# A decoder layer on one core: root scaling on ScalarE, a reordered gated network, filter work spread over the projection, and feed-forward weights loaded during the attention

### Which function is being tuned?

```python
x = _layernorm(x + _L0_attn_ref(x, ...))     # projection, long convolution, gated network
x = _layernorm(x + _L0_xattn_ref(x, ctx))    # causal self-attention plus cross-attention
x = _layernorm(x + _L0_ffn_ref(x, ...))      # feed-forward network of rank 64

# _L0_attn_ref: D = 256, S = 16, K = 3, FF = 672
z = rmsnorm(u, pre_norm_w) @ in_proj_w.T                 # 768 channels
z_pre = depthwise_causal_conv(z, short_w, K=3) + short_b
x2, x1, v = split(z_pre, 3)
h = sum(residues * exp(log_poles * t))                   # filter of each channel
xv = x1 * v
y = (long_conv(xv, h) + xv * D_skip) * x2
y = y @ out_proj_w.T + u
zm = rmsnorm(y, post_norm_w)
return y + gelu(zm @ l1_w.T) * (zm @ l2_w.T) @ l3_w.T

# _L0_ffn_ref
P = x @ U1;  H = gelu(P @ V1 + b1);  Q = H @ U2;  return Q @ V2 + b2
```

### Which lines change?

It has three parts.

In the projection, the scaling of the tokens by the root goes from VectorE to ScalarE. The middle tap of one of the six tiles (the fifth, `SIDE`) is made by ScalarE into a tile of its own and added by GpSimd, so VectorE does 11 taps a sequence in place of 12, that tile's last tap behind the two transposes. The making of the filter tables is spread over steps 0 to 3, their 32 strided loads over steps 5 to 15, about three a step, and the first sequence is loaded ahead of the weights.

```diff
...
+    SIDE = 4
+    DONE = [1, 2, 3, 4, 6, 5]
...
+            for b in range(B):
+                if b + 2 < B:
+                    load(b + 2, b % 2)
+                if b == 4:
+                    store_filters()
+                if b == 5:
+                    sp.wait_ge(f.filt_out, 16 * KT)
+                if b >= 5:
+                    place_filters(3 * (b - 5), min(C, 3 * (b - 4)))
+                store(b, b % 2)
...
+            def norm(b, par):
+                act.wait_ge(rstd_set, b + 1)
+                for q in range(QT):
+                    act.activation(xn[par][:, q, :], xin[par][:, q, :], ACT.Copy, scale=rstd[par][:, q:q + 1]).then_inc(normed, 1)
...
+                    if k == SIDE:
+                        wait(act, side_added, b - 1)
+                        act.activation(side[par][:], ps_z[ct][:], ACT.Copy, scale=tap[:, ct, 1:2]).then_inc(side_set, 1)
+                    if k == 1 and not last:
+                        norm(b + 1, 1 - par)
...
-                if isinstance(b, int) and b == 0:
-                    exponents()
+                if isinstance(b, int) and b < 3:
+                    exponents(b)
...
+                pool.wait_ge(side_set, b + 1)
+                ct = ORDER[SIDE]
+                pool.tensor_tensor(zc[par][:, ct, 1:T], zc[par][:, ct, 1:T], side[par][:, 0:T - 1], ALU.add).then_inc(side_added, 1)
+                if isinstance(b, int) and b < 4:
+                    prepare_filters(b)
...
-                    wait(pe, tap0_done, CT * (b - 1) + k + 1)
+                    wait(pe, tap0_done, CT * (b - 1) + DONE[k])
...
-            def norm(b, par):
-                dve.wait_ge(rstd_set, b + 1)
-                for q in range(QT):
-                    dve.tensor_scalar(xn[par][:, q, :], xin[par][:, q, :], rstd[par][:, q:q + 1], None,
-                                      ALU.mult).then_inc(normed, 1)
...
-                if not last:
-                    norm(b + 1, 1 - par)
...
+                direct = [k for k in range(CT) if k != SIDE]
+                for n, k in enumerate(direct):
+                    ct = ORDER[k]
                     dve.wait_ge(tap2_done, CT * b + k + 1)
                     dve.scalar_tensor_tensor(zc[par][:, ct, 1:T], ps_z[ct][:, 0:T - 1], tap[:, ct, 1:2],
                                              zc[par][:, ct, 1:T], ALU.mult, ALU.add).then_inc(tap1_done, 1)
-                    dve.wait_ge(tap1_done, CT * b + k + 1)
-                    dve.scalar_tensor_tensor(zc[par][:, ct, 2:T], ps_z[ct][:, 0:T - 2], tap[:, ct, 0:1],
-                                             zc[par][:, ct, 2:T], ALU.mult, ALU.add).then_inc(tap0_done, 1)
+                    dve.wait_ge(tap1_done, len(direct) * b + n + 1)
+                    tap0(ct)
                     if k == 3 and not last:
                         low(b + 1, 1 - par)
-                    if k >= 4:
-                        chunk(k - 4)
-                if isinstance(b, int) and b == 2:
+                chunk(0)
+                chunk(1)
+                dve.wait_ge(side_added, b + 1)
+                tap0(ORDER[SIDE])
+                if isinstance(b, int) and b == 3:
...
```

```diff
...
+            def norm(b):
+                act.wait_ge(rstd_set, b + 1)
+                for q in range(QT):
+                    act.activation(yn[:, q, :], y1[:, q, :], ACT.Copy, scale=rstd[:, q:q + 1]).then_inc(normed, 1)
+
             y2_split(0)
             squares(0)
+            norm(0)
             high(0, 0)
             y2_split(1)
 
             def step(b, par):
                 for k in range(FT):
+                    if k == 2 and not is_last(b):
+                        norm(b + 1)
                     act.wait_ge(fed, FT * b + k + 1)
                     wait(act, prod_done, FT * b + k - 1)
                     act.activation(gl[k % 2][:], ps_g[k % 2][0:FM, :], ACT.Gelu_apprx_tanh).then_inc(gelu_done, 1)
...
                         product_high(b, par, k - 1)
                         if is_last(b):
                             early_high(k - 1)
-                    if k == 2 and not is_last(b):
+                    if k == 1 and not is_last(b):
                         squares(b + 1)
                     if k == 4 and not is_last(b):
                         high(b + 1, 1 - par)
+                    if k == 4 and not (isinstance(b, int) and b + 2 >= B):
+                        y2_split(b + 2)
                 product_high(b, par, FT - 1)
-                if not (isinstance(b, int) and b + 2 >= B):
-                    y2_split(b + 2)
             over(act, B, step)
...
-                    if k == 1 and not is_last(b):
+                    if k == 0 and not is_last(b):
                         root(b + 1)
                     if k == 2 and not is_last(b):
                         residual(b + 1, 1 - par)
                     if k == 3 and not (isinstance(b, int) and b == 0):
                         ln_root(b - 1)
-                if not (isinstance(b, int) and b + 2 >= B):
-                    y2_rest(b + 2)
+                    if k == 4 and not (isinstance(b, int) and b + 2 >= B):
+                        y2_rest(b + 2)
             over(pool, B, step)
...
-                wait(pe, r_set, b - 1)
+                wait(pe, r_set, b - 2)
...
-                pe.wait_ge(y1_set, b + 2) if not is_last(b) else None
+                pe.wait_ge(y1_set, B if isinstance(b, int) and b + 3 > B else b + 3)
...
+                    if k == 0 and not is_last(b):
+                        out_product(b + 1)
                     if k == 1 and not (isinstance(b, int) and b == 0):
                         down(b - 1, 1 - par)
-                    if k == 2 and not is_last(b):
-                        out_product(b + 1)
-                    if k == 4 and not is_last(b):
+                    if k == 3 and not is_last(b):
                         turn(b + 1)
...
+                wait(dve, normed, QT * b)
                 dve.tensor_tensor(y1[:], ps_o[:], xin[:], ALU.add).then_inc(y1_set, 1)
-
-            def norm(b):
-                dve.wait_ge(rstd_set, b + 1)
-                for q in range(QT):
-                    dve.tensor_scalar(yn[:, q, :], y1[:, q, :], rstd[:, q:q + 1], None, ALU.mult).then_inc(normed, 1)
...
+                    if k == 0 and not is_last(b):
+                        add_x(b + 1)
                     if k == 1 and not (isinstance(b, int) and b == 0):
                         add_mlp(b - 1, 1 - par)
-                    if k == 2 and not is_last(b):
-                        add_x(b + 1)
-                    if k == 3 and not is_last(b):
-                        norm(b + 1)
+                    if k == 2 and not (isinstance(b, int) and b + 2 >= B):
+                        prepare(b + 2)
                     if k == 4 and not is_last(b):
                         low(b + 1, 1 - par)
-                if not (isinstance(b, int) and b + 2 >= B):
-                    prepare(b + 2)
...
```

```diff
...
+class FeedWeights:
+
+
+    RANK, HID = 64, 1024
+
+    def __init__(self, nc, ctx):
+        self.n = Names(nc, ctx, "fw")
+        self.par_loaded, self.w_high, self.w_low, self.zeroed, self.x2_stored = (
+            self.n.sem(s) for s in ("par_loaded", "w_high", "w_low", "zeroed", "x2_stored"))
+        self.x_loaded = [self.n.sem(f"x_loaded{i}") for i in range(2)]
...
+            def load_feed():
+                sp.wait_ge(weighed, NU * (B - 1))
+                raw_u1, raw_v1, raw_v2 = fw.raw_u1, fw.raw_v1, fw.raw_v2
+                for dst, src in ((raw_u1[:, :, 0, :], w_u1), (raw_u1[:, :, 1, :], w_u1), (raw_v1[0:P // 2, :], w_v1),
+                                 (raw_v1[P // 2:P, :], w_v1), (raw_v2[0:P // 2, :], w_v2), (raw_v2[P // 2:P, :], w_v2),
+                                 (fw.raw_u2[:], w_u2), (fw.bias1[:], b1),
+                                 (fw.bias2[:], bass.AP(b2.tensor, 0, [[0, P], [1, D]])), (fw.ident[:], c_ident_f)):
+                    sp.dma_start(dst, src).then_inc(fw.par_loaded, 16)
+
             def step(b, par):
+                if is_last(b):
+                    load_feed()
...
+            for i in range(2):
+                sp.dma_start(fw.xin[i][:], x2_d[i:i + 1].rearrange("o p q d -> (o p) q d")).then_inc(fw.x_loaded[i], 16)
             sp.wait_ge(x2_set, QT * B)
             sp.dma_start(x2_d[B - 1], r[:]).then_inc(x2_stored, 16)
-            sp.wait_ge(x2_stored, 16 * B)
...
+            def feed_high(k):
+                act.wait_ge(fw.par_loaded, 160)
+                hi, raw = ((fw.u1[0], fw.raw_u1[:].rearrange("p k a r -> p k (a r)")), (fw.v1[0], fw.raw_v1[:]), (fw.v2[0], fw.raw_v2[:]))[k]
+                act.activation(hi[:], raw, ACT.Copy).then_inc(fw.w_high, 1)
...
+                    if is_last(b) and u in FEED_SLOTS:
+                        feed_high(FEED_SLOTS.index(u))
...
+            def feed_low(k):
+                dve.wait_ge(fw.w_high, k + 1)
+                if k == 0:
```

(152 more changed lines are left out.)

### Where does the old version spend its time?

How to read it: one execution, slowest core, us unless ns; L and a number is a source line. 1 busy time by engine, 2 the same in 40 slices (tenths; PEclk the granted TensorE clock), 3 DMA queues, 4 the chain that set the end, 5 groups by cost and what they waited for, 6 DMA issues and landing times. The chain is left out here.

```text
span 2470.5 us, 43737 instructions
## 1 busy us (share of the span) xinstructions
PE 2109.8 (85%) x13056; PEld 1445.7 (59%) x13056; DVE 1622.0 (66%) x2908; ACT 1083.7 (44%) x2100; POOL 855.9 (35%) x1260
## 2 busy tenths in 40 slices
PE   6775968898898885799998998999989899974998
PEld 4554857777777774455555555555555556532554
DVE  7897445555555552777776786767867678733776
ACT  4453223223232321355555554555545555552554
POOL 3232624434344442133333333333333333331222
PEclk9998979999999996999999999999999999996999
DMA  3333011111111114334244242433424424201222
GB/s 103 125 122 120 23 68 35 61 67 58 53 59 68 43 60 103 75 74 104 68 86 93 80 95 70 84 93 73 102 64 90 93 73 103 44 18 63 85 85 68
DMA packets 104522, 188.35 MB, mean 76 GB/s; under 512 B 27800, under 2 KB 77848, under 8 KB 98184
## 3 DMA queue, kind: packets, MB, share of 16 engines
q1 hardware_dynamic: 104328, 185.97, 27.9%
HBM read 110.07 MB, written 58.79 MB: 68 GB/s over the span
## 5 line engine op out<-in xcount | busy, mean ns | idle before, releaser
L1589 DVE TENSOR_REDUCE at_mneg<-at_ps_s 128x1 f32<-128x384 f32 (+3 forms) x704 | 436.9, 636 | 93.0 <-PE at_ps_s L1253 91.0
L1378 ACT ACTIVATE at_pt<-at_ps_w 128x512 f32<-128x512 f32 x640 | 373.8, 597 | 266.0 <-PE at_ps_w L1264 261.6
L1459 POOL TENSOR_SCALAR_AFFINE_SELECT at_pt<-at_pt 128x256 f32<-128x256 f32 (+1 forms) x640 | 232.1, 367 | 586.2 <-ACT at_pt L1378 581.6
L1252 PE MATMUL at_ps_s<-at_ks,at_qs 96*128 96x128 bf16 (+3 forms) x1024 | 263.9, 310 | 21.3 <-DMA at_ks<-parts_d 12.5
L1264 PE MATMUL at_ps_w<-at_qs,at_ks 97*128 97x512 bf16 (+3 forms) x1024 | 245.8, 302 | 20.2 <-issue 16.6
L1252 PEld LDWEIGHTS at_ps_s<-at_ks,at_qs 96*128 96x128 bf16 x1024 | 85.3, 100 | 213.0 <-issue 98.8
L796 POOL TENSOR_TENSOR ml_m_lo<-ml_m,ml_m_hi 112x512 fp32r<-112x512 f32 x96 | 125.9, 1319 | 234.4 <-ACT ml_m_hi L732 234.4
L1279 PE MATMUL at_ps_o<-at_pt,at_val 128*32 128x512 f32 (+3 forms) x2048 | 177.6, 442 | 4.2 <-POOL at_pt L1459 4.1
L1253 PE MATMUL at_ps_s<-at_mask,at_ident 128*128 128x128 bf16 (+2 forms) x704 | 174.5, 248 | 0.0
L1415 POOL TENSOR_TENSOR at_parts<-at_rest,at_parts 128x512 bf16<-128x512 f32 x64 | 75.0, 1171 | 211.1 <-ACT at_parts L1364 211.1
L743 ACT ACTIVATE ml_gl<-ml_ps_g 112x512 f32<-112x512 f32 x96 | 55.3, 591 | 204.9 <-PE ml_ps_u L125 204.9
(11 more groups left out here) (234 smaller groups left out, 5712.4 us busy)
## 6 DMA issues: line engine op xcount, KB each, us to landing
parts_d<-at_parts SPq DMA_DIRECT2D x64, 384.0 KB, 2.5
at_ks<-parts_d SPq DMA_DIRECT2D x192, 128.0 KB, 7.6
at_qs<-parts_d SPq DMA_DIRECT2D x32, 384.0 KB, 5.5
pj_xin<-in_x SPq DMA_DIRECT2D x16, 512.0 KB, 4.3
gate_d<-pj_zc SPq DMA_DIRECT2D x16, 512.0 KB, 2.6
xv_all<-pj_turned_xv SPq DMA_DIRECT2D x16, 512.0 KB, 3.3
ml_turned_y<-xv_all SPq DMA_DIRECT2D x16, 512.0 KB, 3.3
ml_x<-gate_d SPq DMA_DIRECT2D x16, 512.0 KB, 4.2
```

What stands on the lines that cost most here:

```text
L1252: pe.matmul(out[:, i, :], qs[par][0:ROWS, h, toks], ks[par][0:ROWS, h, 0:(qt + 1) * P], start=i == 0, stop=False)
L1378: act.activation(pt[u % RING][:], ps_w[u % 2][:], ACT.Exp, scale=SCALE).then_inc(exped, 1)
L1459: pool.affine_select(out=diag, in_=diag, compare_op=ALU.is_ge, fill=0.0, base=0, pattern=pattern, channel_multiplier=-1).then_inc(cut, 1)
L1589: dve.tensor_reduce(mneg[:, g, h0 % HG:h0 % HG + count, qt], view_score(ps_s[s % 2], qt, count), AX_X, ALU.max, negate=True).then_inc(maxe ...
```

### How long did it take before?

| what | number |
|---|---|
| median of 3 runs | 2476.27 us |
| profiled execution, its own time | 2472.55 us |
| its span in the profile | 2470.5 us |
| busy share: TensorE (PE), VectorE (DVE), ScalarE (ACT), GpSimd (POOL) | 85%, 66%, 44%, 35% |
| projection, 150 to 200 us: busy of 50 us, PE, DVE, ACT, POOL; PE clock | 38.86, 49.16, 28.31, 15.10; 1.00 |
| end of the projection, 220 to 240 us: busy of 20 us, PE, DVE; PE clock | 6.08, 12.16; 0.71 |
| gated network, 600 to 700 us: busy of 100 us, PE, DVE, ACT, POOL; PE clock | 88.92, 53.59, 27.35, 39.39; 0.91 |
| gated network, 700 to 800 us: PE busy of 100 us; PE clock | 86.10; 0.93 |
| attention, 1100 to 2000 us: PE busy of 900 us; PE clock | 826.91; 0.98 |
| attention to feed-forward, 2200 to 2300 us: PE busy of 100 us; PE clock | 59.82; 0.76 |

### What happened to the run time?

New time over old: 0.9587, so faster.

The changed kernel takes 2371.89 us (median of 4 runs, 2370.84 to 2378.05) against 2476.19 us before: a ratio of 0.9587, 95% interval 0.9567 to 0.9607. The profiled spans are 2470.5 and 2369.2 us. Cut at TensorE's first work in each stage, they differ by

What follows compares the result with a forecast made beforehand. The prediction took the gated network as bound by TensorE and one stall of it, the projection by VectorE. Gains of 85 + 17 + 8 + 15 = 125 us gave 2351 us, range 2318 to 2395.

Steps and rivals of the forecast that it cites:

- The transposes' wait would vanish, and the clock come back: Gated network: TensorE's 4.7 us wait a sequence vanishes; clock returns from 0.91 to 0.93 to near 1.0, about 2 us.
- 85 us from the gated network: Gated network: net 5.7 us a sequence from the vanished wait and returning clock, less about 1 us, over 15 sequences.
- what the new order costs: Gated network: transposes to low part covered by one tile only behind ScalarE's queue, about 1 us a sequence given back.
- The count of 15 steps: Gated network: the net gain of 5.7 us was counted over 15 sequences, 85 us.
- 17 us from VectorE's relief in the projection: Projection: VectorE, 98% busy, loses scaling (about 1.0 us) and one tap (0.73 us); counted 1.1 us a sequence.
- 8 us from the spread filter work: Projection: spreading filter work mends the clock dip and the pauses at 30 to 90 us and the end.
- ScalarE come close to 10.5 us a sequence: Projection: ScalarE gains some 2.3 us of work and comes close to 10.5 us a sequence.
- 15 us at the seam: Attention to feed-forward: of TensorE's 26.6 us wait for split weights about 15 go; closing norm, store, block's end remain.
- The rival, a gated network without gain and a projection paced by ScalarE: Delayed down product and gates cancel the gated gain; projection at 13.5 us costs 17 against 15 at seam: 2479 us.

### Why the time fell within the forecast's range and its largest term was wrong

**The sum.** The forecast was a gain of 125 us: 85 in the gated network, 17 + 8 in the projection and 15 at the seam between attention and feed-forward. The profiled spans show 60.0, 23.7 and 20.0 us, and 2.4 us given back in the two stages behind. So 2351 us was 21 us too low: the gated network gave 25 us less than forecast, the seam 5 us more.

**The main cause.** The kernel became 104.3 us faster, and 60.0 us of the 101.3 us between the two profiled spans lie in the gated network. There VectorE's four scalings by the root were held up by GpSimd: 5.5 us a sequence, the first 3.7 us long beside two operations of GpSimd, the second 1.35 us beside a third, and TensorE waited 4.7 us a step for the scaled tokens. With nothing changed but a wait that keeps GpSimd still while VectorE scales, the kernel took 2377.9 us in place of 2476, and the scalings 348 ns on average in place of 1428. Moving the scalings to ScalarE alone gave 2386.0 us, the new order alone (out product after tile 0 in place of 2, transposes after tile 3 in place of 4), which puts them where GpSimd is idle, 2415.8 us. Of the wait of 4.7 us the three leave 0.3, 1.0 and 0 us.

The Trainium skill, GPSIMD Engine Reference, Specifications, states that GpSimd shares its SBUF interfaces with VectorE, and that contention arises for VectorE instructions in a two-port mode or with two SBUF inputs. The traces agree: the product of two SBUF tiles that prepares the out product's input took 1226 ns (median) and up to 3833 ns in the changed kernel, while the product of gate and up tile, with one input in PSUM, took 673 to 690 ns there. ScalarE's scalings of the same shape took 492 to 511 ns. The Trainium skill, VectorE: DVE Perf Modes, Mode 2×_2P, counts an fp32 tensor-by-scalar operation within SBUF among the two-port ones; this is the kind that was held.

**The transposes' wait would vanish, and the clock come back: right.** The forecast gave as the reason the tiles and the down product that the new order puts between out product and transposes. The order alone does take the wait away, so that reason holds; why a scaling took 1428 ns here and 327 ns in the projection it left open, and so it missed that this alone could be cured. TensorE waits 0 us there in the steady steps; its granted clock from 600 to 700 us rose from 0.91 to 1.00, and its busy time a step fell from 31.2 us (87.4% of 35.7) to 29.5 us (93.3% of 31.6), 1.7 us for the 2 that the forecast counted.

**85 us from the gated network: wrong, 60.0 us.** The step that failed is what the new order costs, counted as 1 us a step. It measured 2.2 us: 0.7 us for the transposed tokens' low part, which was foreseen, and 1.5 us for the out product's low part, which was not. The out product moved two tiles forward, and the subtraction on GpSimd that feeds it only one. A regular step went from 35.8 to 31.6 us, 4.2 us (4.7 + 1.7 - 2.2) and not 5.7. The count of 15 steps was too large as well: the first two steps together gained 0.6 us, and in the first TensorE waited 3.4 us for a product of VectorE that stood behind its preparation of a later sequence, whose sum took 3.8 us beside GpSimd's work. So the 15 steps gained 55.3 us; the other 4.7 us of the stage lie ahead of the first and behind the last. With the order undone and everything else kept, the changed kernel took 2340.9 us, so the order gave back 31 us: 1.5 us in each of 13 steps, 11 us in the first two. Of the 1.5 us of a regular step the waits account for 1.3 (2.2 us against 0.9 us in that run). That they are its cause is read from the traces and not shown: making the out product's high part two tiles sooner and its low part one did not settle it, since ScalarE then waited 3.5 us for its input and the kernel took 2401.5 us.

**17 us from VectorE's relief in the projection and 8 us from the spread filter work: the sum held, the parts did not.** The stage lost 23.7 us. The last ten steps went from 12.5 to 11.65 us, 8.7 us in all, 0.87 us a step for the 1.1 expected: VectorE fell from 98% to 92% busy and waits for ScalarE's taps (7.3 us between 80 and 200 us). The forecast let ScalarE come close to 10.5 us a sequence; its busy share before, 28.31 of 50 us, is 7.1 us, with the 2.3 us added 9.4, and 9.1 us was measured (39.02 of 50 us). The first steps gained 9.3 us, 2.6 of them by the earlier start, and the stage's end 5.7 us. This is read from the two traces; no run took the parts of this stage one by one. In the three other profiles with the old projection it took 242.0 to 244.6 us, and in the two others with the new one 221.4 and 222.3 us, so the gain of the stage is 20 to 24 us.

**15 us at the seam: 20 us.** The wait fell from 26.6 to 6.5 us. The forecast left 11.6 us for the closing norm, the store and the block's end; what TensorE waits for there now is the block's end. In the other profiles the seam took 26 to 28 us without this part of the change and 6.5 us with it.

**The rival, a gated network without gain and a projection paced by ScalarE: it did not come** (its terms add up to 2478 us, not 2479). The gated network's half of it was there in small: with the scalings on ScalarE, the new order cost 31 us.

### What carries over to other kernels?

When one operation's mean is four times that of the same shape elsewhere, look at its minimum and maximum and at what the neighbour engine does in that time, before the order is changed: keeping the neighbour still may be worth as much as moving the work. Two cures of the same wait do not add, and the one that moves more brings waits of its own, so each is timed alone. An operation that is moved forward needs everything that feeds it moved as far, back to the engine that is busy in front of it; here the step that was moved less far became the new wait, and no run moved the whole chain.

### What did the runs show of the hardware?

The hold-up is not shared evenly. In the kernel before, in 15 of the 16 sequences, the first of VectorE's four fp32 scalings of 128x256 took 3.66 to 3.68 us, the second 1.35 us and the other two 0.33 to 0.36 us. In one of these steps the first scaling began at 632.28 us, beside a GpSimd operation that ended at 633.5 us; GpSimd's next one began at 633.46 us, by its record, and ended at 635.8 us. The waiting scaling did not get its turn between the two: it ended at 635.95 us. GpSimd itself was not slowed: that second operation took 2.34 us beside the scaling, and 2.41 us in the median where it was kept from running beside the scalings.

In the changed kernel the same befell the layer norm's scalings (1470 ns on average from 550 to 800 us, up to 3705), without a wait of TensorE behind them: the hold-up moved to where no one waits. It came with the order: over the whole stage they took 1331 ns on average with the new order alone, and 467 ns in the kernel before and with the scalings moved alone.

With the scalings moved alone, TensorE's step fell from 35.8 to 30.1 us when its pause fell from 4.7 to 1.0 us: 2.0 us more than the pause, with the granted clock up from 0.91 to 1.00. In the kernel before, TensorE stood still for 4.5 us up to 637.8 us, and from 637.9 to 641.3 us the clock that it was granted was half (0.50, so 1.2 GHz); from 641.4 to 668 us it was full again (1.00, 2.4 GHz). In the changed kernel it stayed at 1.00 from 369.5 to 840 us.
